# Newest keys' values as 32-row products, and new rows stored ahead of the experts' weights

**Trace summary.** One profiled execution on the slowest core, in us unless ns is written; L12 is line 12 of the kernel. 1 busy time (PEld: TensorE's weight loads), 2 busy tenths in 40 slices (PEclk: granted clock), 3 DMA queues, 4 the chain that ended last, 5 costly groups with the idle time before them and its releaser, 6 DMA issues. The chain is left out here.

```text
span 586.1 us, 10785 instructions
## 1 busy us (share of the span) xinstructions
PE 496.5 (85%) x4159; PEld 373.7 (64%) x4159; DVE 361.2 (62%) x777; ACT 252.6 (43%) x548; POOL 261.8 (45%) x240
## 2 busy tenths in 40 slices
PE   2998799999998999998879899378989898199963
PEld 0686368886886888777644347256868675098851
DVE  2757478886786787736765557933557666334323
ACT  6287753343433434344753516442455434034330
POOL 5056435554443787685530000676461007345550
PEclk9999999999999999999979999665699879689995
DMA  5574591000000122130000029210000002498316
GB/s 170 183 261 178 240 253 28 1 1 1 0 1 1 55 62 65 54 110 3 2 2 1 1 72 402 81 35 17 23 19 2 2 1 81 160 310 263 106 56 215
DMA packets 24722, 51.51 MB, mean 88 GB/s; under 512 B 4264, under 2 KB 16705, under 8 KB 23520
## 3 DMA queue, kind: packets, MB, share of 16 engines
q1 hardware_dynamic: 18704, 40.62, 20.3%
q0 software_dynamic: 5968, 10.22, 5.8%
HBM read 43.99 MB, written 12.37 MB: 96 GB/s over the span
## 5 line engine op out<-in xcount | busy, mean ns | idle before, releaser
L753 PE MATMUL ps<-x_split,gate_up_split 128*128 128x512 f32 x384 | 96.4, 393 | 0.1
L753 PEld LDWEIGHTS ps<-x_split,gate_up_split 128*128 128x128 f32 x384 | 72.0, 188 | 17.2 <-issue 1.5
L2057 POOL DMA_INDIRECT wbig<-new_kv,prepi x40 | 42.3, 1058 | 79.7 <-DMA new_kv<-work 68.6
L940 POOL TENSOR_TENSOR gate_up_split<-wbig,gate_up_split 128x768 fp32r<-128x768 f32 (+1 forms) x24 | 41.5, 1732 | 52.4 <-ACT gate_up_split L882 52.3
L864 DVE TENSOR_TENSOR hidden_split<-work,hidden_split 128x512 fp32r<-128x512 f32 x34 | 37.6, 1105 | 23.1 <-ACT hidden_split L929 22.4
L1997 POOL DMA_INDIRECT chosen<-work,wbig x31 | 30.5, 984 | 34.3 <-ACT work L1982 22.3
L775 PE MATMUL ps<-hidden_split,down_split 128*128 128x512 f32 x160 | 42.5, 395 | 2.6 <-issue 1.4
L929 ACT ACTIVATE hidden_split<-work 128x512 fp32r<-128x512 f32 x34 | 21.4, 630 | 50.2 <-DVE work L859 48.7
L946 POOL TENSOR_TENSOR down_split<-wbig,down_split 128x384 fp32r<-128x384 f32 (+1 forms) x24 | 29.1, 1212 | 25.9 <-ACT down_split L889 25.8
L2057 POOL DMA_INDIRECT wbig<-in_cache_dram,prepi x32 | 33.5, 1047 | 7.7 <-issue 7.4
L775 PEld LDWEIGHTS ps<-hidden_split,down_split 128*128 128x128 f32 x160 | 29.8, 188 | 10.6 <-issue 4.2
(11 more groups left out here) (338 smaller groups left out, 1182.6 us busy)
## 6 DMA issues: line engine op xcount, KB each, us to landing
work<-in_wE_dram SPq DMA_DIRECT2D x1, 5376.0 KB, 16.2
wbig<-in_wF_dram SPq DMA_DIRECT2D x3, 1664.0 KB, 6.9
sorted<-wmid SPq DMA_DIRECT2D x1, 3999.0 KB, 16.9
wbig<-in_wG_dram SPq DMA_DIRECT2D x1, 3072.0 KB, 10.4
wbig<-in_wE_dram SPq DMA_DIRECT2D x6, 384.0 KB
wbig<-chosen SPq DMA_DIRECT2D x8, 256.0 KB, 4.9
wbig<-sorted SPq DMA_DIRECT2D x1, 1935.0 KB
wmid<-in_wE_dram SPq DMA_DIRECT2D x5, 384.0 KB
```

Of the source, the lines that this page charges most:

```text
L753: mm = nc.tensor.matmul(o, self.gus[:, w % 2, a, 2 * m + k, :], self.xs[:, b, k, n * HALF:(n + 1) * HALF], start=(k == 0 and a == b), stop ...
L940: nc.gpsimd.tensor_tensor(self.gus[:, k % 2, 1, 0:self.gu_chunks], self.gate_up[:, :, j * P:(j + 1) * P], self.gus[:, k % 2, 0, 0:self.gu_ ...
L2057: return nc.gpsimd.indirect_dma_start(dst, None, table, bass.IndirectOffsetOnAxis(ap=rows.bitcast(U32), axis=0), **({} if bound is None el ...
```

**Starting point.**

| what | value |
|---|---|
| time, median of 3 | 584.11 us (583.64 to 591.91) |
| profiled execution: its own time, its span | 588.04 us, 586.1 us |
| granted TensorE clock, mean | 0.92 |
| busy: PE, DVE, ACT, POOL | 496.5, 361.2, 252.6, 261.8 us |
| stretch of the paged attention's blocks | about 381 to 470 us |
| moved by DMA | 51.51 MB, mean 88 GB/s |

**Reference program.**

```python
def _L1_cond2_ref(x, Wq, Wk, Wv, Wo, q_norm_scale, k_norm_scale, k_blocks, v_blocks, block_tables, kv_lens):
    q, k, v = ...                      # 8 query heads, 4 key heads of 32
    q = _rope(_rms(q, q_norm_scale), pos)
    k = _rope(_rms(k, k_norm_scale), pos)
    k_blocks = k_blocks.at[blk, :, off, :].set(k.transpose(0, 2, 1, 3))
    v_blocks = v_blocks.at[blk, :, off, :].set(v.transpose(0, 2, 1, 3))
    k_all, v_all = ...                 # the blocks that block_tables names
    scores = jnp.einsum('bghtd,bgsd->bghts', qg, k_all) * SCALE
    allowed = (kpos <= pos) & (kpos > pos - WINDOW)      # WINDOW = 128
    p = jax.nn.softmax(jnp.where(allowed, scores, -jnp.inf), axis=-1)
    o = jnp.einsum('bghts,bgsd->bghtd', p, v_all)
    return o @ Wo.T
# then a top-2 mixture of 16 experts and one shared expert on the result
```

**Patch.** The masked copies go. The product for the last 32 keys takes only the sequence's own 32 rows of the tile, as weights and as moving data. Each set of four such products (one a head) waits for the set of the sequence before. The two stores to `new_kv` are issued ahead of the load of the experts' weights, which now waits for the first five gathers. The whole diff:

```diff
--- before.py
+++ after.py
@@ -1370,7 +1370,6 @@
         pT = cut(wmid, 0, 1024).rearrange("p (b a q) -> p b a q", b=4, a=2)
         plast = cut(wmid, 1024, 256).rearrange("p (a b j) -> p a b j", a=2, b=4)
         plastT = cut(wmid, 1280, 512).rearrange("p (r a q) -> p r a q", r=2, a=2)
-        vlast = cut(wmid, 1792, 1024).rearrange("p (r b f) -> p r b f", r=2, b=4)
         pex = cut(wmid, 5120, 960).rearrange("p (r a j) -> p r a j", r=3, a=2)
 
         page_free = MOE_COLS + wP_d.shape[1]
@@ -1517,7 +1516,6 @@
             def values(q4):
                 pe.wait_ge(sem("page_lT"), q4 + 1)
                 pe.wait_ge(sem("page_pT"), 4 * q4 + 4)
-                pe.wait_ge(sem("page_vlast"), q4 + 1)
                 if q4:
                     pe.wait_ge(sem("page_o"), q4)
 
@@ -1528,8 +1526,13 @@
                             q = slice((g % 2) * 64, (g % 2) * 64 + 64)
                             v = slice(32 * g, 32 * g + 32)
                             if last:
-                                nc.tensor.matmul(o, vlast[:, q4 % 2, j, v], plastT[:, q4 % 2, g // 2, q],
-                                                 start=True, stop=False)
+                                new = slice(32 * j, 32 * j + 32)
+                                if g == 0 and 4 * q4 + j:
+                                    pe.wait_ge(sem("page_pv_new"), 4 * q4 + j)
+                                mm = nc.tensor.matmul(o, kv[new, B + q4, P:2 * P][:, v], plastT[new, q4 % 2, g // 2, q],
+                                                      start=True, stop=False)
+                                if g == GRP - 1:
+                                    mm.then_inc(sem("page_pv_new"), 1)
                             else:
                                 mm = nc.tensor.matmul(o, kv[:, 4 * q4 + j, P:2 * P][:, v], pT[:, j, g // 2, q],
                                                       start=False, stop=True)
@@ -2104,14 +2107,15 @@
             sp.dma_start(wpage, wP_d).then_inc(sem("ld_wP"), 16)
             sp.wait_ge(sem("lin_scaled"), 16)
             sp.wait_ge(sem("lin_mem"), 4)
-            by_expert = wE_d.rearrange("(e p) f -> p e f", p=P)
-            sp.dma_start(w_high, by_expert[:, LOW:NE + 1, :]).then_inc(sem("ld_wE"), 16)
-            sp.dma_start(w_low, by_expert[:, 0:LOW, :]).then_inc(sem("ld_wE_low"), 16)
             for n in range(2):
                 sp.wait_ge(sem("page_rot"), n + 1)
                 sp.wait_ge(sem("page_v_raw"), n + 1)
                 sp.dma_start(new_kv[n * HALF:(n + 1) * HALF, :].rearrange("(g p) f -> p g f", p=P),
                              newkv[:, 4 * n:4 * n + 4, :]).then_inc(sem("page_new"), 16)
+            sp.wait_ge(sem("overlay0"), 16 * 5)
+            by_expert = wE_d.rearrange("(e p) f -> p e f", p=P)
+            sp.dma_start(w_high, by_expert[:, LOW:NE + 1, :]).then_inc(sem("ld_wE"), 16)
+            sp.dma_start(w_low, by_expert[:, 0:LOW, :]).then_inc(sem("ld_wE_low"), 16)
             sp.wait_ge(sem("sent"), 16 * 2 * NT)
             sp.wait_ge(sem("ffn_up_done"), moe.count("up_done", 2))
             for n, t in enumerate((slice(0, 4), slice(4, NE), slice(NE, N_TILE))):
@@ -2156,26 +2160,12 @@
             order = [t for q4 in range(B // 4) for t in [B + q4] + list(range(4 * q4, 4 * q4 + 4))]
             pool.wait_ge(sem("page_new"), 32)
 
-            def last_values(q4):
-                pool.wait_ge(sem(f"overlay{q4 % 4}"), 16 * 5 * (q4 // 4 + 1))
-                if q4 == 0:
-                    pool.wait_ge(sem("fold_done"), 1)
-                if q4 >= 2:
-                    pool.wait_ge(sem("page_pv"), q4 - 1)
-                nc.gpsimd.tensor_tensor(vlast[:, q4 % 2], kv[:, B + q4, P:2 * P].unsqueeze(1).to_broadcast([P, 4, P]),
-                                        const("quad").unsqueeze(2).to_broadcast([P, 4, P]), ALU.mult)\
-                    .then_inc(sem("page_vlast"), 1)
-
             pool.wait_ge(sem("page_rot"), 2)
             for n, t in enumerate(order):
                 q4 = n // 5
                 if q4 >= 4 and n % 5 == 0:
                     pool.wait_ge(sem(f"overlay{q4 % 4}"), 16 * 5)
                 gather(kv[:, t, :], new_kv, new_rowi[:, t:t + 1], T - 1).then_inc(sem(f"overlay{q4 % 4}"), 16)
-                if n % 5 == 4 and n >= 10:
-                    last_values(n // 5 - 2)
-            last_values(B // 4 - 2)
-            last_values(B // 4 - 1)
             moe.gpsimd(pool)
             experts_gpsimd(pool)
```

**Predicted.** The prediction took TensorE to set the pace in the changed stage, with GpSimd's masked copies off the path. It summed 584.1 - 3.8 (gathers) + 3 (waits) - 1 or so to about 582.5 us, range 575 to 589.

**Outcome.** Run time went up by 4.5%.

The changed kernel took 615.61 us (median of 10 runs, 609.88 to 619.53); the kernel before, beside it on the same chips, 588.02 us (10 runs, 583.64 to 591.91). The ratio is 1.0446, 95% interval 1.0394 to 1.0499: slower by 4.5%. Ratios here are taken over the runs in the chip's faster state alone, so they need not equal the quotient of the two medians. The profiled execution took 607.75 us with a span of 606.0 us, 19.9 us more than the span before. So the profile shows most of the loss, but not all of the 27.6 us between the medians.

What follows compares the result with a forecast made beforehand.

Steps and rivals of the forecast that it cites:

- the gathers no longer wait behind the masked copies: GpSimd's forty gathers should end near 418 us; two blocks with gathers in flight drop from 9.4 to 7.5 us, saving 3.8.
- The order of the stores: Stores ahead of the experts' weights: gathers start some 4 us earlier, gaining nothing alone, as TensorE's first key product awaits VectorE.
- The products: On TensorE's path, 32-row products cost what 128-row ones do; 31 waits between sets add about 0.1 us each, 3 in all.
- The rival named: Weights' load delays gathers, stalls TensorE around 380 to 395 us; full clock a block later; about 592 us, no chance given.

**Why the prediction was wrong.**

The forecast was 582.5 us (575 to 589), a small gain. Measured were 615.61 us against 588.02, ratio 1.0446.

**The main cause** is the unbroken run of gathers. GpSimd issued 40 indirect gathers, from the seventh on 1.3 us apart, with nothing between them once the masked copies were gone. TensorE's results reached VectorE and ScalarE up to 21 us late until the run ended. The first seven of 32 sequences took 40.6 us instead of 16.9, which is 23.6 us. With six idle multiplications put on GpSimd, five of them between the gathers, these sequences took 15.4 us again, and the kernel 603.03 us against 587.80. With only GpSimd's waits for TensorE's value products put back they took 20.6 us, and the kernel 595.16 us against 581.85, ratio 1.0197. Both kept the 32-row products, so those do not make the delay. With the new products and the old order of the loads the kernel was slower still (618.99 against 587.80 us), so the load of the weights is not needed for it. With 30 of the gathers moving no rows it stayed at 607.52 against 581.85, so the moving of rows is not it.

**The step that failed** is "the gathers no longer wait behind the masked copies", booked as 3.8 us won. Its premise held: blocks with gathers in flight are slow because of them. With no copies but five gathers in flight a block took 9.66 us at full clock, and 8.45 without gathers. But the step counted only the two blocks that would be rid of gathers, not what more gathers in a row would do to the sequences that they fall on: 23.6 us. The kernel before gave the sign in its own chain of waits: 2.73 us at 390 and 1.71 us at 398, put down to "another core or an unknown queue" on a single core, while gathers were issued. The gathers ended at 422 us and not near 418, as the first six came 1.3 to 2.1 us apart. The gain itself came in part: the two blocks went from 9.4 us to 8.45 each, dearer products counted, and from the seventh sequence on the changed kernel was 3.3 us faster in all.

**The order of the stores** alone was said to give nothing. With only the stores moved ahead of the weights the kernel gained 0.8%: 582.14 us against 587.80, ratio 0.9918 (0.9879 to 0.9958). In its profile the full clock (2.4 GHz) was granted for most of 404 to 412 us and all of 412 to 420, where the kernel before still had half of it (1.2 GHz) in both. Why it is back sooner was not tested.

**The products** were put at 3 us for all waits, on the premise that a 32-row product costs what a 128-row one does. The premise fell, and the term was too small. A block of four sequences at full clock took 7.5 us before and 8.45 after, 0.95 more; if every block inside the stage lost as much, that would be some 7 us (an estimate). With the waits alone and 128-row products it took 8.05 us, or 0.13 us a wait, near the 0.1 of the forecast; the other 0.4 us came with the 32 rows, which had been put at nothing. How much the waits cost beside 32-row products was not run. In the timeline each change from a 32-row to a 128-row set costs: the sets without a wait start 0.25 us after the set ahead, against 0.14 with the waits alone and about 0.12 before. The Trainium skill, "TensorEngine Tiling (Array Packing)", Key Properties, says that changing the tiling mode drains TensorE; the trace agrees with it here, though no run kept 32-row products and changed mode less often.

**The rival named** in the prediction, 592 us, had TensorE stalled by the weights' load and the clock back a block later. The stall came, but not from the load: with the weights loaded ahead of the stores, and done before, it came all the same, and with the same load beside gathers that the copies still broke nothing was lost. The clock did come back later: 0.71 of full in 430 to 440 us, where the kernel before had 0.97 in 420 to 430.

The sum as measured in the profiles: +1.4 us ahead of the stage, +23.6 in the first seven sequences, -3.3 in the others (the dearer products are inside these), about -2 behind them, 19.9 in all. The medians of unprofiled runs are 27.6 us apart; the 8 us more lie in executions that no profile shows.

**What to carry to other kernels.**

A wait on an engine off the critical path can be worth keeping: here it broke a run of gathers, and when it went the kernel lost 4.5%; put back alone, it took away more than half of that. Before taking work away from between DMA issues on GpSimd, look in the chain for waits with an unknown releaser and at what GpSimd issues during them; then issue no gather earlier than its block needs. Fewer rows in a product saved no time here, and mixing the two row counts cost some: compare the start distances of neighbouring products, not their row counts.

**What the runs showed of the hardware.**

While GpSimd issued indirect gathers 1.3 us apart without a break, results of TensorE were seen by the other engines up to 21.4 us after their recorded end (402.38 to 423.80 us). TensorE itself saw them late where it waited for its own product (1.70 us in the kernel with idle multiplications as breaks). VectorE's results reached ScalarE and TensorE at once in the same stretch (a maximum that ended at 409.61 us, its exponential at 409.64; a scaling that ended at 410.28, its transpose at 410.33). This hold did not begin with the gathers: in the changed kernel the first three sequences, computed during gathers 12 to 16, followed each other 1.93 us apart. It ended 1.6 to 3.4 us after the last gather's end in the three kernels with one unbroken run. It does not need moved rows (0.02 MB in 35 us on the gathers' queue). Single multiplications of 1.04 us after every five gathers, from the fifteenth gather on, took it away from the first seven sequences (15.4 us instead of 40.6) and left delays of up to about 3 us behind them. What inside the chip holds the results, and whether the matmuls or only their signals are late, stays open: the ends of matmuls in the profile are modelled.
